# A two-layer kernel: other places for row maxima, the first B spread, and the seam between the layers

### Which function is being tuned?

```python
# x: (4, 512, 128).  Layer 0: Mamba scan plus a mixture of 32 experts (top 4, and a shared one)
xn = _layernorm(x)
x = x + _L0_attn_ref(xn, ...) + _L0_ffn_ref(xn, ...)
#   scan:  h = exp(delta * A) * h + delta * B * u ;  y = sum over 16 states of h * C
#          y = (y + u * D) * silu(res) ;  return y @ W_out
#   ffn:   sum over e of combine[:, e] * (silu(g) * v) @ down[e]
# Layer 1: causal attention with 16 heads of 8 plus a gated FFN of 384, side by side
xn = _layernorm(x)
x = x + _L1_attn_ref(xn, ...) + _L1_ffn_ref(xn, ...)
#   q, v have low-rank terms: query @ Aq @ Bq * 4 ; rope ; softmax ; @ wo
```

### What does the change do?

The spread of B for periods 2 and 3 is issued ahead of the loop over periods, behind the second value product, and not in the loop's first pass. In the last pass, the low-rank products and the output product of batch 0 go ahead of the last value product, and the turn of batch 0 goes ahead of the down products. The seam's other pieces are put in another order on TensorE, VectorE and ScalarE. The 22 early chunks of maxima lie in the FFN of batches 2 and 3 alone, 11 in each; before, 4 lay in batch 1 and 9 in each of the others. The functions that move keep their waits, but the low-rank products wait for 68 SiLUs by another name of the same count (17 for each of 4 batches).

```diff
         value(1)
+        spread_b(2)
         gate(3)
         gate(4)
         for n in range(1, NN):
             b, i, x = n // N, n % N, unit(n)
             if n == NN - 1:
+                low_rank_products()
+                mamba(0)
                 value(x + 1)
-            if n % 2 == 1:
+            if n % 2 == 1 and n > 1:
                 spread_b(n + 1)
...
             if n % 2 == 1:
                 sums((n - 3) // 2)
+            if n == NN - 1:
+                turn_mixed(0)
             if i >= 2:
                 down(x - 2)
...
     def early_chunks(b, k):
-        if b == 1:
-            return [k - 4] if k >= 4 else []
-        if b == 0:
-            return []
-        n = 4 + 9 * (b - 2) + k
-        return [n] if k < 7 else [n, n + 1]
+        n = NCH * (b - 2) + (0, 2, 3, 4, 6, 7, 8, 9)[k]
+        return range(n, n + (2, 1, 1, 2, 1, 1, 1, 2)[k])
...
     # TensorE, behind the scan stage (the low-rank products and mamba(0) were its first pieces)
-        mamba(0)
         mamba(1)
-        turn_mixed(0)
         T["last_sums"]()
+        turn_xn(0)
         T["last_down"](2)
         turn_mixed(1)
+        rotated(0, 0)
+        T["last_down"](1)
+        T["last_down"](0)
         mamba(2)
-        turn_xn(0)
-        T["last_down"](1)
-        mamba(3)
-        rotated(0, 0)
-        T["last_down"](0)
         gate(0)
         up(0)
         turn_xn(1)
+        mamba(3)
         turn_mixed(2)
...
         up(4)
-        early(1, 4)
         rotated(1, 1)
-        early(1, 5)
         gate(5)
-        early(1, 6)
         up(5)
-        early(1, 7)
         down(1)
...
     # ScalarE
+        std_of(0)
         T["last_y"]()
-        std_of(0)
...
     # VectorE
         mix_outputs(0)
         lora_weights()
-        mix_outputs(1)
         statistics(0)
         normalise_input(0)
-        mix_outputs(2)
+        mix_outputs(1)
         statistics(1)
         normalise_input(1)
+        mix_outputs(2)
         rope(0, 0)
...
         hidden(4)
-        early(1, 4)
         rope(1, 1)
-        early(1, 5)
-        early(1, 6)
         hidden(5)
-        early(1, 7)
         add_ffn(1)
```

More of the change, by code:

```diff
@@ L57 @@
 SCALE = float(DH) ** -0.5
+MAMBA, MIXED, LORA = (4, 2, 4, 6), 0, 3
 def prepare(nc, D, T, ctx):
@@ L512, in mix @@
                        "hidden_done", "hC_done", "y_done"))
+    mamba_ready, mixed_ready, mixed_turned, x1_ready = (T[n] for n in (
+        "mamba_ready", "mixed_ready", "mixed_turned", "x1_ready"))
     block = T["block"]
@@ L632, in sums, with mamba, turn_mixed, low_rank_products @@
             mm.then_inc(sums_done, 1)
+        def mamba(b):
+            pe.wait_ge(y_done, HALVES * (b + 1))
+            if b == 0:
+                pe.wait_ge(dBu_done, BATCH * PERIODS)
+            elif b == 2:
+                pe.wait_ge(mixed_ready, 1)
+            elif b == 3:
+                pe.wait_ge(hidden_done, BATCH * (PERIODS + 1))
+            for k in range(HALVES):
+                mm = nc.tensor.matmul(bank[:, MAMBA[b], :], T["w_out"][:, k, :], u[:, b, k, :],
+                                      start=(k == 0), stop=(k == 1))
+            mm.then_inc(mamba_ready, 1)
+        def turn_mixed(b):
+            pe.wait_ge(mixed_ready, b + 1)
+            if b >= 1:
+                pe.wait_ge(x1_ready, b)
+            else:
+                pe.wait_ge(scan_done, BATCH * PERIODS)
+            for n in range(TPB):
+                mm = nc.tensor.transpose(bank[:, MIXED, n * P:(n + 1) * P], u[:, b, 1, n * P:(n + 1) * P],
+                                         T["ident"][:])
+            mm.then_inc(mixed_turned, 1)
+        def low_rank_products():
+            pe.wait_ge(T["w1_in"], 16 * T["n_w1"])
+            pe.wait_ge(silu_ready, BATCH * M)
+            for k in range(2):
+                mm = nc.tensor.matmul(bank[:, LORA, k * P:(k + 1) * P], T["lora_a"][:, k, :], T["lora_b"][:, k, :],
+                                      start=True, stop=True)
+            mm.then_inc(T["lora_ready"], 1)
         spread_b(0)
@@ L668, in _ @@
                 value(x + 1)
+        T["mamba"], T["turn_mixed"] = mamba, turn_mixed
         T["last_sums"] = lambda: sums(NN // 2 - 1)
@@ L831, in layer1 @@
     bank = T["bank"]
-    MAMBA, MIXED, XN, LORA = (4, 2, 4, 6), 0, (1, 7), 3
+    XN = 1, 7
     HG_BANK, ROT_BANK, HV_BANK, X_BANK, VAL_BANK = 2, 3, 5, 6, 6
@@ L853, in layer1 @@
     table_in, wo_in, eps_set, w_cast = (T[n] for n in ("table_in", "wo_in", "eps1_set", "w_cast"))
-    rows_in, ones_set, lora_ready, w_ready = (sem(n) for n in ("rows_in", "ones_set", "lora_ready", "w_ready"))
-    mamba_ready, mixed_ready, mixed_turned, x1_ready = (sem(n) for n in (
-        "mamba_ready", "mixed_ready", "mixed_turned", "x1_ready"))
+    rows_in, ones_set, w_ready = (sem(n) for n in ("rows_in", "ones_set", "w_ready"))
+    lora_ready, mamba_ready, mixed_ready, mixed_turned, x1_ready = (T[n] for n in (
+        "lora_ready", "mamba_ready", "mixed_ready", "mixed_turned", "x1_ready"))
     stat_done, aggr_done, std_done, rstd_done, xn_ready, turned, xnT_ready = (sem(n) for n in (
@@ L1017, in _ @@
     def _(pe):
[L1018 to L1040, removed]
         def turn_xn(b):
@@ L1219, in project @@
             mm.then_inc(o_ready, 1)
[L1221 to L1226, removed]
-        mamba(0)
+        mamba, turn_mixed = T["mamba"], T["turn_mixed"]
         mamba(1)
-        turn_mixed(0)
         T["last_sums"]()
+        turn_xn(0)
         T["last_down"](2)
         turn_mixed(1)
+        rotated(0, 0)
+        T["last_down"](1)
+        T["last_down"](0)
         mamba(2)
-        turn_xn(0)
-        T["last_down"](1)
-        mamba(3)
-        rotated(0, 0)
-        T["last_down"](0)
         gate(0)
@@ L1645, in program @@
                      "table_in", "wint_in", "wo_in", "w_cast", "eps1_set", "B_ready", "g_ready", "v_ready", "silu_ready",
-                     "dBu_done", "scan_done", "hidden_done", "hC_done", "y_done", "y_kept", "out_kept"):
+                     "dBu_done", "scan_done", "hidden_done", "hC_done", "y_done", "y_kept", "out_kept",
+                     "lora_ready", "mamba_ready", "mixed_ready", "mixed_turned", "x1_ready"):
             T[name] = ctx.enter_context(nc.semaphore(name))
```

### What did one profiled run look like?

One profiled execution on the slowest core, in us unless ns is written; L12 is line 12 of the kernel. 1 busy time (PEld: TensorE's weight loads), 2 busy tenths in 40 slices (PEclk: granted clock), 3 DMA queues, 4 the chain that ended last, 5 costly groups with the idle time before them and its releaser, 6 DMA issues.

```text
span 573.2 us, 8045 instructions
## 1 busy us (share of the span) xinstructions
PE 518.4 (90%) x2712; PEld 233.8 (41%) x2712; DVE 464.6 (81%) x661; ACT 338.3 (59%) x495; POOL 310.1 (54%) x336
## 2 busy tenths in 40 slices
PE   2999867999999999999999989959979999999995
PEld 1533222333333333333333224535555656656553
DVE  6397488999999999999999996846878778777731
ACT  2439869766666737666576511621136776767773
POOL 2000045999799997989799994545761122111110
PEclk9999669999999999999999999989999999999999
DMA  8321691553634446253433119358333223233100
GB/s 253 134 65 70 208 343 67 174 166 122 201 127 147 148 157 209 70 182 117 164 111 110 58 35 192 88 132 198 111 113 86 67 65 99 55 87 79 29 23 18
DMA packets 46974, 69.93 MB, mean 122 GB/s; under 512 B 5579, under 2 KB 23987, under 8 KB 46355
## 3 DMA queue, kind: packets, MB, share of 16 engines
q1 hardware_dynamic: 46774, 69.33, 39.9%
q0 software_dynamic: 160, 0.10, 0.1%
HBM read 57.09 MB, written 11.93 MB: 120 GB/s over the span
## 4 chain that ended last, share of the span: by engine, by line
PE 52%; DVE 18%; issue 12%; ACT 11%; POOL 3%; DMA 2%; SPq 1%; DVEq 0%; POOLq 0%; ACTq 0%
PE bank L591 7%; PE bank L1187 6%; PE bank L602 6%; PE bank L615 6%; PE bank L1170 6%; PE bank L1127 5%; DVE bank L771 5%; DVE rowmax L1495 3%; PE bank L579 3%; PE bank L630 3%; PE bank L1102 2%; ACT dA L683 1%; DVE h L781 1%; ACT probs L1362 1%; PE bank L1062 1%
## 5 line engine op out<-in xcount | busy, mean ns | idle before, releaser
L801 POOL TENSOR_TENSOR hC<-h,c_rep 128x1024 f32<-128x1024 f32 x64 | 151.0, 2359 | 95.8 <-DVE h L781 93.5
L781 DVE TENSOR_TENSOR_SCAN h<-dA,bank 128x1024 f32<-128x1024 f32 x64 | 146.2, 2285 | 2.2 <-ACT dA L683 0.2
L1495 DVE TENSOR_REDUCE rowmax<-bank 128x1 f32<-128x384 f32 (+3 forms) x176 | 104.5, 635 | 32.0 <-PE bank L1127 31.5
L683 ACT ACTIVATE dA<-delta_rep,A 128x512 f32<-128x512 f32 (+1 forms) x128 | 81.8, 710 | 24.8 <-DVE h L781 24.6
L807 POOL TENSOR_TENSOR ffn_rows<-ffn_rows,w_rep 128x512 f32<-128x512 f32 x64 | 81.1, 1268 | 3.5 <-PE bank L615 3.5
L771 DVE TENSOR_TENSOR bank<-du_rep,bank 128x1024 f32<-128x1024 f32 x64 | 78.2, 1222 | 2.8 <-PE bank L579 2.8
L591 PE MATMUL bank<-xnP,gate_g 128*128 128x512 f32 x128 | 71.5, 643 | 9.6 <-ACT silu_g L693 9.4
L1362 ACT ACTIVATE probs<-bank 128x896 f32<-128x896 f32 x64 | 59.0, 921 | 35.9 <-PE bank L1170 34.8
L693 ACT ACTIVATE silu_g<-bank 128x512 f32<-128x512 f32 x68 | 38.8, 596 | 64.7 <-PE bank L591 64.5
L602 PE MATMUL bank<-xnP,gate_v 128*128 128x512 f32 x128 | 68.9, 621 | 3.5 <-DVE ffn_rows L759 1.7
L615 PE MATMUL bank<-ffn_rows,down 128*128 128x512 f32 x128 | 68.7, 618 | 0.0
(11 more groups left out here) (172 smaller groups left out, 741.0 us busy)
## 6 DMA issues: line engine op xcount, KB each, us to landing
w_rep<-comb_dram SPq DMA_DIRECT2D x64, 256.0 KB, 3.2
delta_rep<-delta_dram SPq DMA_DIRECT2D x32, 256.0 KB, 4.0
du_rep<-du_dram SPq DMA_DIRECT2D x32, 256.0 KB, 3.6
c_rep<-c_dram SPq DMA_DIRECT2D x16, 256.0 KB, 3.5
q_rows<-q_stack SPq DMA_DIRECT2D x32, 96.0 KB
k_rows<-k_stack SPq DMA_DIRECT2D x32, 96.0 KB
q_free<-q_stack SPq DMA_DIRECT2D x32, 96.0 KB
q_stack<-qk_parts SPq DMA_DIRECT2D x4, 384.0 KB, 2.5
```

The source lines that it names most:

```text
L683: ins = nc.scalar.activation(dA[:, n % A_SLOTS, g, g:], delta_rep[:, r % REP_SLOTS, g, g:], ACT.Exp, scale=scale)
L781: nc.vector.tensor_tensor_scan(row(h[:, n % 2]), row(dA[:, n % A_SLOTS]), row(bank[:, DBU:DBU + 2, :]), 0.0, ALU.mult, ALU.add).then_inc(s ...
L801: nc.gpsimd.tensor_tensor(hC[:, n % C_SLOTS], h[:, n % 2], c_rep[:, q, :].unsqueeze(1).to_broadcast([P, 2, SEQ]), ALU.mult).then_inc(hC_do ...
L1495: nc.vector.reduce_max(rowmax[:, t % 2, i, heads[0]:heads[-1] + 1], src, AX_X).then_inc(max_done, 1)
```

### How long did it take before?

| what | value |
|---|---|
| median of three runs | 575.69 us |
| the profiled execution's own time | 575.01 us |
| its span in the trace | 573.2 us |
| mean granted TensorE clock | 0.973 |
| TensorE busy | 518.4 us (90%) |
| VectorE busy | 464.6 us (81%) |
| ScalarE busy | 338.3 us (59%) |
| GpSimd busy | 310.1 us (54%) |

### What did the forecast say?

It priced the wait that ends last at three places: -11 us (FFN) + 2.8 (chunks) + 2 (reduction waits) + 1.5 (scan start), about -4.7 us. Put slightly larger, this gave 570.5 us, range 566.5 to 574.0.

### Did it help?

Faster: a run takes 0.66% less time than it did.

The changed kernel takes 573.85 us, the median of 20 runs (571.22 to 576.17); the kernel before, run 20 times in all, takes 577.95 us (574.76 to 581.38). The ratio is 0.9934 with a 95% interval of 0.9915 to 0.9954, so the change is worth about 3.8 us (2.7 to 4.9). It is faster, as forecast; the forecast was 5.2 us, counted from the 575.69 us of the first three runs.

A forecast was written before the change was run, and what follows sets the result against it.

The forecast's parts named there:

- FFN of layer 1: TensorE in batch 1: without the four maxima chunks the down product needs nothing of the stack, starting 11 us sooner.
- the seam's share: Handover to layer 1: the 2.5 us by which rope and the stack's stores come sooner, included in the 11 us.
- the four chunks of maxima: FFN of batches 2 and 3: the chunks moved there take back about 2.8 us, some 0.7 us each.
- the third chunk's wait: Head of batches 2 and 3: waiting for the first reduction costs about 1.3 us, another 2 us for two batches.
- The seam: Handover to layer 1: first turn near 347.5 instead of 350.32, rope and the stack's stores about 2.5 us sooner.
- The start of the scan: Scan of period 2: early spread of B delays the gate product and ScalarE's dA, costing about 1.5 us.
- its bad case: TensorE waits some 2.5 us more per batch in 2 and 3, scan start costs 3 us: about 577 us; slower 0.08.
- The last step of the sum: Whole kernel: the total of about -4.7 us was put slightly larger, since some waits hide each other.

The follow-up runs named there:

- run 20: Not a label but a count: the kernel before, unchanged, was run 20 times in all; median 577.95 us (574.76 to 581.38).

### Why was the prediction right in its direction and too large?

The main cause of the measured gain is TensorE's order in the FFN of layer 1. In the kernel before, TensorE stood 5.85 us in batch 1 for the first stack of q and k, and a pair of products right behind that wait took 2.02 us and not 1.02; with the row maxima moved out of batch 1 and nothing else changed, the kernel took 0.9925 of the time of before (0.9891 to 0.9959), about 4.3 us less. With the seam's order alone it took 0.9960 (0.9915 to 1.0005). The early spread of B alone cost 0.54% (1.0021 to 1.0088), 3.1 us, where 1.5 us had been forecast; that is enough to account for a gain of 3.8 us (0.9934) in place of the forecast 5.2. In the changed kernel itself the price is not settled: with the spread put back it took 0.9912 (0.9875 to 0.9949), 1.3 us less by the middle values, with room for nothing as for 3 us.

- **FFN of layer 1: right.** The forecast had the down product of batch 1 start 11 us sooner, the seam's share included. Counted from the start of the last scan it started after 38.81 us, and after 48.75 in the kernel before: 9.94 us sooner. The forecast had 2.8 us of this taken back by the four chunks of maxima, which now run in batches 2 and 3, and 2 us by the third chunk's wait for the first one's reduction when two chunks fill both banks, 4.8 in all. From that down product to the last sum with the FFN the kernel took 36.23 us, and 32.11 before: 4.12 us. The wait at the third chunk was forecast as 1.3 us and measured as 1.30 to 1.33; it comes twice in a batch and not once, as the chunks of the batch's second half are doubled too. Net forecast 6.2 us, measured 5.82.
- **The seam: right in kind, rope's part half the size.** The first turn of the mixed output was forecast 2.8 us sooner; counted from the start of the last scan it came after 4.15 us, and after 7.41 in the kernel before, so 3.3 us sooner. But rope of batch 0, and with it the stores of the stack, was forecast 2.5 us sooner and came 1.3 us sooner (15.42 us behind the last scan, 16.73 in the kernel before). The second batch's layernorm stands before rope in VectorE's order, as it did, but now waits 1.45 us for its turn on TensorE, and the third output product keeps VectorE another 0.80 us.
- **The start of the scan: the step that failed.** The forecast saw the wait that ends last there, the scan's wait for ScalarE's decays dA, and that an early spread of B on TensorE delays the gate product behind which that dA is made. It priced this at 1.5 us, "with nothing behind it that would give this back"; 3 us stood only in its bad case, and without a reason. Measured alone it cost 3.1 us. As a delay of the chain it is only 0.4 to 1.0 us (with TensorE's idle stretch filled, 265.97 and 266.10 us from the first to the last scan, against 265.15 to 265.58 in three kernels without the early spread and without a fall of the clock). What the forecast left out is what the longer idle stretch does: TensorE idles 4.26 us and not 3.00, because the spread is no longer there for it to do and SiLU comes later, and behind it the granted clock fell to 0.50, the lower of its two levels (1.2 GHz), in both traces that have the early spread and no fill. Delay and fall together make the scan stage 5.55 us longer in the changed kernel's profiled execution. Over all executions of the early spread alone they cost the 3.1 us. Four useless products in the idle stretch took about 3.7 us off that kernel (1.0054 to 0.9990, intervals apart), and the clock stayed at 1.00, which shows the cause there. In the changed kernel the same four products kept the clock as well, but the time, 0.9915 (0.9884 to 0.9946), is not told apart from 0.9934.
- **The last step of the sum: without a number.** From -4.7 us the forecast went to -5.2, as some waits would hide each other. No run shows that; the gain came out smaller than the sum. With 3.1 us for the spread in place of 1.5, the forecast's own sum gives -3.1 us, against the measured 3.8 us of gain.

The Trainium skill, on the page "TensorE: Matmul & The Clock Gate", section "What's actually happening", puts it as "the default state is throttled, and activity releases the throttle". The traces agree: 0.50 behind the idle stretch, 1.00 behind the same stretch filled with products that nobody reads. The release was not at once: the clock was 0.50 from 96 to 104 us, with TensorE busy all that time.

The terms measured one by one: from the last scan to the last sum with the FFN the new order takes 75.04 to 75.06 us in three traces (the changed kernel as it is, with the spread put back, with the fill), and the old order 80.86, 81.37 and 82.42 us in three (the kernel before as it is, with early spread and fill, with the early spread). That is a gain of 5.8 to 7.4 us; less 3.1 us for the spread it makes 2.7 to 4.3, and the measured 3.8 us lies within it, so no further cause is needed, though none is ruled out. The three ratios of the parts alone (0.9925, 0.9960, 1.0054) add up to 0.9939, near the 0.9934 of the whole. Why the old order varies by 1.6 us was not followed up. The two profiled executions differ the other way, by 1.2 us: 0.50 for a later start of the scan, 5.55 for the early spread with the fall of the clock, 5.82 off for the seam and the FFN, 0.97 at the end. By one pair of traces the change would have been slower.

What stays open: how often the clock falls at the start of the scan in either order. It fell in both traces with the early spread and no fill, and in one of four with the old order. The mean granted clock of each execution says more, though not where the clock fell. The changed kernel has 0.965 to 0.975 in all 20 executions, and with the fill 0.976 to 0.982 in all six. With the spread put back it has both: 0.976 to 0.980 in four of ten executions, of 567.6 to 570.0 us, and 0.972 and less in the others, of 572.1 us and more. So it may be that with the early spread the clock falls in nearly every execution, and with the old order in some of them, and that the difference is most of the spread's price; that is read from means and not shown.

### What carries over to other kernels?

An instruction moved earlier for a consumer that waits for something else delays whatever stood behind it; read what ends the consumer's last wait before moving. When a change lengthens an idle stretch of TensorE, price the products behind the stretch at the lower clock as well, and look at the granted clock in more than one execution. A wait for data from another engine's stores is better met with work that needs none of it, even where the moved work then pays some waits of its own: here some 10 us sooner against 4 us given back.

### What did the runs show of the hardware that was not expected?

- The low clock outlasts the idle stretch by far: in the kernel after it was 0.50 from 96 to 104 us, with TensorE busy for 8.00 of 8.00 us; eight short products that started at 102.39 us still took 1.94 us, where the kernel before took 1.06 for as many at 97.29 us. The idle stretch of 4.26 us so cost 5.0 and 5.3 us in the two kernels that were also traced with it filled (scans of 271.13 against 266.10 us, 271.26 against 265.97).
- With the same code up to that point, the clock falls in one execution and not in another: an idle stretch of 3.00 us was followed by products at full speed in the kernel before (1.13 us for a pair) and at half speed in the kernel with the chunks moved (2.08 us).
- Adding products can save time: with four more, which the trace records as eight, the kernel before with the early spread took about 3.7 us less (1.0054 to 0.9990 of before).
